# Inverse norms of q and k in the attention layers: a power on GpSimd in place of ScalarE's logarithm and exponential

### What is the reference?

```python
def l2norm(t):
    return t / jnp.clip(jnp.linalg.norm(t, axis=-1, keepdims=True), 1e-12)
...
def rotary_xpos(q, k):
    ...
    q = q * cos * scale + rotate_half(q) * sin * scale
    k = k * cos / scale + rotate_half(k) * sin / scale
    return (q, k)
...
def _layer(x, wqkv, qs, ksc, wo, lg, lb, w1, b1, w2, b2):
    b, n, _ = x.shape
    h = shift_token(x)
    qkv = h @ wqkv
    q, k, v = jnp.split(qkv, 3, axis=-1)
    ...
    q = l2norm(q) * qs
    k = l2norm(k) * ksc
    q, k = rotary_xpos(q, k)
    o = local_attention(q, k, v)
    o = o.transpose(0, 2, 1, 3).reshape(b, n, INNER)
    x = x + o @ wo
    h = shift_token(x)
    mu = h.mean(-1, keepdims=True)
    var = h.var(-1, keepdims=True)
    h = (h - mu) / jnp.sqrt(var + 1e-05) * lg + lb
    h = h @ w1 + b1
    a, g = jnp.split(h, 2, axis=-1)
    h = a * jax.nn.gelu(g, approximate=False)
    x = x + h @ w2 + b2
    return x
```

### What was edited?

ss is first held at 1e-24 or above by VectorE, in place, right after the sums; then GpSimd raises it to the power -0.5 with a tensor_tensor operation against a tile of -0.5 and writes rc. This stands in GpSimd's list between the addition that makes ck and the multiplication that makes krn. ScalarE's Ln (with a tile of 1e-30 as bias) and Exp, the tile rr and VectorE's later min with 1e12 are gone. The clip now stands in VectorE's list directly behind the sums of unit k+1, ahead of norm, value_chunk and add_to_z. The row maximum and the next sums wait for the power.

```diff
--- before.py
+++ after.py
@@ -624,7 +624,7 @@
 W1C = 2 * KH * P
 UPC = W1C + 2 * KH + 2
 MASKED = -1e30
-TINY = 1e-30
+TINY = 1e-24
 DV = DH + 1
 TURNS = LAYERS * BATCH
 UNITS = TURNS * TILES
@@ -645,7 +645,6 @@
     mask_f = sb("mask_f", [P, 2, P])
     mask = sb("mask", [P, 2, PAIRS, P], BF16)
     ident16 = sb("ident16", [P, P], BF16)
-    tiny = sb("tiny", [P, 1])
     loads = ((base, "rot_base"), (gain, "qk_gain"), (mask_f, "mask"), (wqkv, "wqkv"), (wo, "wo"), (w2, "w2"), (b2, "b2"), (up, "up"))
     with nc.Block() as block:
         @block.sync
@@ -653,7 +652,7 @@
             for dst, name in loads:
                 sp.dma_start(dst[tuple([slice(None)] * len(dst.shape))], dram[name]).then_inc(S.load, 16)
     return dict(S=S, wqkv=wqkv, wo=wo, w2=w2, b2=b2, up=up, base=base, gain=gain, tab=tab, mask_f=mask_f, mask=mask,
-                ident16=ident16, tiny=tiny, loads=len(loads))
+                ident16=ident16, loads=len(loads))
 
 
 def at_least(eng, sem, count):
@@ -674,13 +673,13 @@
     with ExitStack() as ctx:
         sb = lambda n, s, t=F32: ctx.enter_context(nc.sbuf_tensor(f"a1_{n}", s, t))
         pb = lambda n, k: ctx.enter_context(nc.psum_tensor(f"a1_{n}", [P, k, 512], F32))
-        S = semaphores(nc, ctx, "a1", "own zT hT_half hT proj_q proj_k proj_v sq_q sq_k rot_q rot_k ss_q ss_k ln rn clip qr kr krn "
+        S = semaphores(nc, ctx, "a1", "own zT hT_half hT proj_q proj_k proj_v sq_q sq_k rot_q rot_k ss_q ss_k clip rn qr kr krn "
                        "qt kt qT kT v sim0 sim1 mraw max0 max1 exp0 exp1 pt0 pt1 PT0 PT1 av rinv o ot oT wo z_att shift fst fvar "
                        "frs fn fnt fnT up gate value gelu hid down z_ffn b2 skew0 skew1 skew2 skew3")
         hT = sb("hT", [P, SEQ + 1])
         ft = sb("ft", [P, TILES, D])
         sq = sb("sq", [P, 2, INNER1])
-        ss, rr, rc = sb("ss", [P, 2 * HEADS]), sb("rr", [P, 2 * HEADS]), sb("rc", [P, 2, 2 * HEADS])
+        ss, rc = sb("ss", [P, 2 * HEADS]), sb("rc", [P, 2, 2 * HEADS])
         cq, sq_rot = sb("cq", [P, INNER1]), sb("sq_rot", [P, INNER1])
         ck, sk_rot = sb("ck", [P, INNER1]), sb("sk_rot", [P, INNER1])
         qr, krn = sb("qr", [P, INNER1]), sb("krn", [P, INNER1])
@@ -704,7 +703,6 @@
                 dve.memset(kT[:, :, 0:WINDOW], 0.0).then_inc(P_, 1)
                 dve.memset(v[:, :, :, DH:DV], 1.0).then_inc(P_, 1)
                 dve.memset(v_skew[0:WINDOW, 0, :, :], 0.0).then_inc(P_, 1)
-                dve.memset(w["tiny"][:, :], TINY).then_inc(P_, 1)
                 dve.wait_ge(w["S"].load, w["loads"] * 16)
                 dve.tensor_copy(w["mask"][:, :, :, :], spread(w["mask_f"][:, :, :], 2, PAIRS)).then_inc(P_, 1)
                 dve.tensor_copy(w["ident16"][:, :], con["ident"]).then_inc(P_, 1)
@@ -928,13 +926,6 @@
                     at_least(act, summed, k)
                     act.activation(sq[:, i, :], psA[:, i, :], ACT.Square).then_inc(sem, 1)
 
-            def inverse_norms(k):
-                act.wait_ge(S.ss_q, k + 1)
-                act.wait_ge(S.ss_k, k + 1)
-                at_least(act, S.clip, k)
-                step(act, act.activation(rr[:, :], ss[:, :], ACT.Ln, bias=w["tiny"][:, :]), S.ln, k + 1)
-                act.activation(rr[:, :], rr[:, :], ACT.Exp, scale=-0.5).then_inc(S.rn, 1)
-
             def exponentials(k, r):
                 act.wait_ge(mx[r], k + 1)
                 at_least(act, pt[r], k)
@@ -1006,8 +997,6 @@
                     gate_chunk(n - 1, 2)
                 if is_unit(k):
                     copy_probabilities(k, 0)
-                if is_unit(k + 1):
-                    inverse_norms(k + 1)
                 if is_unit(k):
                     copy_probabilities(k, 1)
                 if j == 1 and is_turn(n - 1):
@@ -1024,7 +1013,6 @@
             load_ln_exp(nc, act)
             copy_z(0)
             squares(0)
-            inverse_norms(0)
             copy_qk(0)
             for n in range(TURNS + 1):
                 for j in range(TILES):
@@ -1039,6 +1027,9 @@
                 pool.wait_ge(S.rot_k, k + 1)
                 step(pool, pool.tensor_tensor(ck[:, :], ck[:, :], sk_rot[:, :], ALU.add), S.kr, k + 1)
                 pool.wait_ge(S.clip, k + 1)
+                at_least(pool, ex[0], k - 1)
+                at_least(pool, ex[1], k - 1)
+                step(pool, pool.tensor_tensor(rc[:, k % 2, :], ss[:, :], con["mhalf"][:, 0:2 * HEADS], ALU.pow), S.rn, k + 1)
                 at_least(pool, S.kt, k)
                 pool.tensor_tensor(heads(krn[:, :]), heads(ck[:, :]), spread(rc[:, k % 2, HEADS:2 * HEADS], 2, DH),
                                    ALU.mult).then_inc(S.krn, 1)
@@ -1083,16 +1074,13 @@
             def sum_squares(k, i):
                 made, sem = ((S.sq_q, S.ss_q), (S.sq_k, S.ss_k))[i]
                 dve.wait_ge(made, k + 1)
-                at_least(dve, S.ln, k)
+                at_least(dve, S.rn, k)
                 dve.tensor_reduce(ss[:, i * HEADS:(i + 1) * HEADS], heads(sq[:, i, :]), AX.X, ALU.add).then_inc(sem, 1)
 
             def clip(k):
-                dve.wait_ge(S.rn, k + 1)
-                if k >= 2:
-                    dve.wait_ge(S.krn, k - 1)
-                    dve.wait_ge(ex[0], k - 1)
-                    dve.wait_ge(ex[1], k - 1)
-                dve.tensor_scalar(rc[:, k % 2, :], rr[:, :], 1e12, None, ALU.min).then_inc(S.clip, 1)
+                dve.wait_ge(S.ss_q, k + 1)
+                dve.wait_ge(S.ss_k, k + 1)
+                dve.tensor_scalar(ss[:, :], ss[:, :], TINY, None, ALU.max).then_inc(S.clip, 1)
 
             def copy_v(k):
                 j = k % TILES
@@ -1102,7 +1090,7 @@
 
             def row_max(k, r):
                 dve.wait_ge(sim[r], k + 1)
-                dve.wait_ge(S.clip, k + 1)
+                dve.wait_ge(S.rn, k + 1)
                 at_least(dve, ex[r], k)
                 step(dve, dve.tensor_reduce(mraw[:, r, :], psS[:, r, :].rearrange("p (h c) -> p h c", h=PAIRS), AX.X,
                                             ALU.max, negate=True), S.mraw, 2 * k + r + 1)
@@ -1166,6 +1154,7 @@
                     rotate(k + 1, 1)
                     sum_squares(k + 1, 1)
                     sum_squares(k + 1, 0)
+                    clip(k + 1)
                 if j == 1 and is_turn(n - 1):
                     norm(n - 1)
                 if j == 0 and is_turn(n - 2):
@@ -1174,8 +1163,6 @@
                     value_chunk(n - 1, 0)
                 if j == 3 and is_turn(n - 1):
                     value_chunk(n - 1, 2)
-                if is_unit(k + 1):
-                    clip(k + 1)
                 if j == 0 and is_turn(n - 1):
                     add_to_z(n - 1, psF[:, 0, :], S.wo, S.z_att)
                 if j == 2 and is_turn(n - 1):
```

### What does the profiler show before the change?

One profiled execution on the slowest core, in us unless ns is written; L12 is line 12 of the kernel. 1 busy time (PEld: TensorE's weight loads), 2 busy tenths in 40 slices (PEclk: granted clock), 3 DMA queues, 4 the chain that ended last, 5 costly groups with the idle time before them and its releaser, 6 DMA issues. The chain is left out here.

```text
span 2164.8 us, 30944 instructions
## 1 busy us (share of the span) xinstructions
PE 1486.0 (69%) x9867; PEld 950.5 (44%) x9931; DVE 1216.3 (56%) x3172; ACT 992.6 (46%) x2106; POOL 718.5 (33%) x738
## 2 busy tenths in 40 slices
PE   3478782667786777786677786641788788854485
PEld 1244441445464455564455564430343344323374
DVE  5788865555655555655555655415655555542274
ACT  5555535445655555655555555514322222223252
POOL 1578783222222222222222222203222221225465
PEclk9577765788988888988888988865787777855698
DMA  1000002010100100100000100006000000000320
GB/s 45 1 1 1 1 1 81 18 23 19 23 17 15 23 21 19 23 17 15 23 21 18 23 17 16 20 5 207 5 5 5 5 5 0 0 0 35 99 66 17
DMA packets 44998, 51.73 MB, mean 24 GB/s; under 512 B 21025, under 2 KB 32163, under 8 KB 44722
## 3 DMA queue, kind: packets, MB, share of 16 engines
q1 hardware_dynamic: 42066, 43.53, 7.6%
q0 software_dynamic: 2784, 6.35, 0.9%
HBM read 17.15 MB, written 11.97 MB: 13 GB/s over the span
## 5 line engine op out<-in xcount | busy, mean ns | idle before, releaser
L943 ACT ACTIVATE a_prob<-a_psS,a_nmax,a_rc 128x128 f32<-128x128 f32 x512 | 193.4, 465 | 171.1 <-DVE a_nmax L1109 170.9
L1038 POOL TENSOR_TENSOR a_qr<-a_cq,a_sq_rot 128x512 f32<-128x512 f32 x64 | 81.4, 1271 | 479.4 <-DVE a_sq_rot L1081 479.4
L770 PE MATMUL a_psA<-s_wqkv,a_hT 128*128 128x512 f32 x384 | 184.8, 618 | 1.4 <-ACT a_hT L975 1.4
L1116 DVE RECIPROCAL a_rinv<-a_psA 128x8 f32<-128x8 f32 x64 | 13.3, 207 | 259.7 <-PE a_psA L828 259.7
L844 PE MATMUL a_psT<-con_sb,a_fn 128*128 128x128 f32 x64 | 17.8, 434 | 164.9 <-DVE a_fn L1138 164.9
L950 ACT COPY a_probT<-a_psS 128x512 f32<-128x512 f32 x128 | 76.7, 600 | 113.1 <-PE a_psS L805 113.1
L1107 DVE TENSOR_REDUCE a_mraw<-a_psS 128x4 f32<-128x512 f32 x128 | 88.5, 692 | 59.4 <-PE a_psS L788 59.4
L1495 POOL TENSOR_TENSOR s_Cdec<-s_dec,s_xc 64x512 f32<-64x512 f32 x32 | 42.6, 1330 | 222.4 <-ACT s_dec L1463 222.4
L427 POOL TENSOR_TENSOR s_root<-s_ss,con_sb 128x4 f32<-128x4 f32 x104 | 104.7, 1007 | 30.7 <-DVE s_ss L384 27.4
L859 PE MATMUL a_psT<-a_fnT,s_up 128*128 128x512 f32 x192 | 96.9, 630 | 25.1 <-DVE a_hid L1146 24.2
L520 PE MATMUL s_psY<-s_hC,con_sb 128*128 128x320 f32 x208 | 110.7, 638 | 0.0
(11 more groups left out here) (278 smaller groups left out, 4107.5 us busy)
## 6 DMA issues: line engine op xcount, KB each, us to landing
a_v_skew<-a_v SPq DMA_DIRECT2D x112, 130.0 KB, 2.3
by_expert<-s_pad SPq DMA_DIRECT2D x1, 5050.5 KB, 30.0
e_blk<-by_expert SPq DMA_DIRECT2D x39, 129.5 KB, 2.1
s_wts<-ew SPq DMA_DIRECT2D x8, 515.0 KB, 8.6
a_ft<-y_tok SPq DMA_DIRECT2D x16, 128.0 KB
s_xin<-xn_tok SPq DMA_DIRECT2D x8, 256.0 KB, 2.3
a_ft<-y_tok SPq DMA_DIRECT2D x16, 127.0 KB
s_wqkv<-wqkv SPq DMA_DIRECT2D x1, 1536.0 KB, 7.9
```

The lines of the kernel that those rows point to most:

```text
L770: pe.matmul(psA[:, i, :], h, w["wqkv"][:, layer(n), i, :], start=True, stop=True).then_inc(sem, 1)
L943: last = act.activation(prob[:, r, p, :], psS[:, r, p * P:(p + 1) * P], ACT.Exp, bias=nmax[:, r, p:p + 1], scale=rc[:, k % 2, h:h + 1])
L1038: pool.tensor_tensor(qr[:, :], cq[:, :], sq_rot[:, :], ALU.add).then_inc(S.qr, 1)
```

### What were the times without the change?

| | before |
|---|---|
| median of 3 runs | 2166.6 us |
| the profiled execution's own time | 2166.59 us |
| its span in the profile | 2164.8 us |
| mean granted TensorE clock | 0.793 of full speed |
| busy: TensorE / VectorE / ScalarE / GpSimd | 1486.0 / 1216.3 / 992.6 / 718.5 us |
| attention layers | about 380 to 1400 us of the span |
| in that stretch busy: TensorE / VectorE / ScalarE / GpSimd | 749.4 / 569.6 / 554.5 / 259.6 us of 1020 us |

### What happened to the run time?

Run time went up by 3.0%.

The kernel after the change takes 2232.2 us (median of 4 runs, 2229.2 to 2233.1) beside 2166.4 us before: ratio 1.0299, 95% interval 1.0283 to 1.0316, or 66 us more. The profiled execution has a span of 2230.7 us beside 2164.8 us.

What follows compares the result with a forecast made beforehand. The prediction took TensorE's waits for krn, made on GpSimd, to bound the attention layers. Onto 2166.4 us before, 47 us for later krn, 5 us for VectorE's clip and a few us for the clock gave 2221 us, range 2203 to 2242.

Steps and rivals of the forecast that it cites:

- The path: TensorE's k transposes wait for krn in a turn's fourth unit, 19 times over the stage, 25.0 us before the change.
- 19 places: Where TensorE already stood idle for krn before the change; each was to come 2.5 us later, 47 us together.
- The power's length: On GpSimd ahead of krn: 16 columns take 3.5 us, by an estimated slope of 0.21 us a column.
- the term of 47 us: TensorE's added wait for krn: a start 2.5 us later, counted 19 times over the stage.
- Later by how much, and where: krn starts near 18.8 instead of 16.33 on the fourth unit's timeline, 2.5 us later, and so each of 19 times.
- The first unit of a turn: With its project_out, a wait or other work hides part of a krn delay there; no cost given.
- The third unit: krn had 2.5 us of room and would end at about 1005.5, just in time for its use at 1005.55.
- The clip: On VectorE ahead of norm and value_chunk: about 0.2 us in two units of each of 15 turns, 5 us.
- ScalarE: Without Ln and Exp it gets back some 0.6 us a unit, off the path.
- The clock: TensorE's longer idle time may lower its clock for the output matmuls: a few us more.
- The strongest way to the other side: The power takes 1.1 us for 16 columns, krn starts as before, 2165 us; same 0.03, faster 0.03.

### Why the prediction held, and where its steps were off

The main cause is the time that the power takes on GpSimd, 2.91 us for 128x16, in series between the end of ck and the start of krn. TensorE's k transposes wait for krn, and the output matmuls and the next unit's scores stand behind them. That is the mechanism that was forecast. It was tried on one chip, with ft (the tile that holds the feed-forward's input) moved to the end of SBUF in all three changed kernels. With the power replaced by a 0.22 us product and nothing else of the change undone the kernel took 2158.9 us; with the power in place, 2228.1 us. With only k's half of it (1.65 us) ahead of krn it took 2187.5 us, although GpSimd then had more to do. The kernel before took 2167.5 us there. So what counts is krn's start, not GpSimd's load, nor the clip's place, nor ScalarE's relief.

Step by step:

- **The path.** Forecast: the norm chain decides in the fourth unit of a turn and in the first turn, 19 places. The traces bear this out. In the fourth unit krn's lateness went one for one into the time (1.97 us, krn starting 3.17 us after ck instead of 1.20). At the five places of the start and the first turn krn starts 3.17 us after ck instead of 0.76, 2.41 us later, and the k transposes fall back by 12.4 us, 2.5 us in the mean, though by 1.4 to 4.2 us in the single ones. The 14 + 5 places give 14 x 1.97 + 5 x 2.41 = 40 us.
- **The power's length.** Forecast: 3.5 us, from a mean of 1.87 us for 8 columns. It is 2.91 us. The group of 20 powers of 8 columns mixes two lengths: its median is 1.64 us and its longest 2.74 us, and the powers cut in half here took 1.65 and 1.64 us. From 1.02 us for 4 and 1.64 us for 8 columns the slope is 0.16 us a column, and 16 columns come to 2.9 us. So the power was taken 0.6 us too long, and the term of 47 us was 7 us too large.
- **Later by how much, and where.** Forecast: one delay of 2.5 us for all 19 places. It was 1.97 us in the fourth units and 2.41 us in the first turn. The old chain was not the same everywhere: krn started 0.76 us after ck in the first turn and 1.20 us in the fourth units, which the row of one unit did not show.
- **The first unit of a turn.** This is the step that missed. Forecast: a wait or other work hides part of a delay there, and the sum had nothing for it. krn is 2.4 us later than it was, its room was 1.4 us, TensorE now waits 0.85 us for it, and the k transposes come 1.15 us later in a steady turn. Over the 15 first units behind the first turn this makes 20.6 us. In the changed kernel it was not given back in the next unit, where the transfers that fill ft took 11.1 us instead of 10.1. With ft at another address they took 10.1 us again and the second unit gave back 0.81 us, but the turn stayed 68.2 us long: in the 10 us behind the fourth unit's wait the time at the lower clock grew from 3.4 to about 6 us.
- **The third unit.** Forecast: krn just in time. krn ended 0.8 us ahead of its use, since the power is shorter than thought.
- **The clip.** Forecast: 5 us for its place ahead of norm (the normalisation of the feed-forward's input) and value_chunk. From the end of the sums to the end of norm it is 1.55 us instead of 1.36, and the second and third unit together lose 0.29 us a turn, 4 us in all. That fits, though no run undid the clip's place alone.
- **ScalarE.** Forecast: some 0.6 us a unit back, off the path. It is 27 us of busy time in 64 units, 0.4 us each. With the power's time taken out and all else of the change kept, the kernel was 9 us faster than before; more than that ScalarE's relief did not bring.
- **The clock.** Forecast: a few us. In the changed kernel no net loss shows: over 13 steady turns the granted clock is 0.88 after and 0.87 before. It does matter for what a saving is worth: with ft moved, VectorE waited 15.5 us less for its transfers and the kernel gained at most some 4 us. During each turn's 10 us wait for norm, and shortly behind the 2.85 us wait for krn, the granted clock falls to 0.50; the row below is from the wait for norm. The Trainium skill, "TensorE: Matmul & The Clock Gate", section "What's actually happening", gives 1.2 GHz as the clock of an idle or cold TensorE; the trace agrees, half of 2.4 GHz being the granted 0.50.

The busy time of TensorE, its weight loads, VectorE, ScalarE and GpSimd, and then the granted clock, in 10 us of which the first 5.7 belong to a wait for norm (the kernel after):

```profile
1025.00:1035.00 10.00, 2.93 (x13) 2.54 (x14) 5.45 (x17) 1.26 (x2) 7.43 (x5) 0.50 0.11 27
```

Added up place by place from the two timelines, the k transposes of the last unit stand 66 us behind: 40.0 us from the 19 forecast places, 20.6 us from the first units, 3.5 us from the second and third units, and 2.0 us that were there when the stage began, in code that is the same. The forecast was 2221 us and the measurement 2232.2 us. A term 7 us too large hid part of the 20.6 us left out; that the number came within 11 us is in part luck: these two errors stand against each other.

The strongest way to the other side, that the power would cost little more for 16 columns than for 4, is refuted by the profile: 2.91 us for 16 columns beside 1.02 us for 4.

### What carries over to other kernels?

Before small work moves to an idle engine, ask what stands behind it in that engine's list: GpSimd was busy a quarter of the time here, yet 2.91 us in series ahead of krn cost 66 us, and putting the half that krn needs first won back 40 us. Count also the places that had a little room: 1.4 us of room against a delay of 2.4 us cost some 20 us here. Take the length of an operation from the median of one form, not from a mean that mixes instances of two lengths, and read the old slack in each place of the cycle, not in one. Where TensorE falls to its lower clock in every turn, as here, a saved microsecond may bring less than one.

### What did the runs show of the hardware that was not expected?

- A power on GpSimd took about 0.16 us more for each column of 128 partitions: 0.88, 1.02, 1.64 and 2.91 us for 3, 4, 8 and 16 columns (some of 8 columns took 2.74), where a product of the same 128x16 shape took 0.22 us.
- Three SBUF-to-SBUF transfers into ft, 1023 pieces of 256 bytes together, took 10.1 us with ft at bytes 113728, 193280 or 193376 of a partition, and 11.1 us at 113696, in every turn. Only addresses differ between the changed kernel with 11.1 us and the one with 10.1 us. At 113696 about 220 pieces of a turn took 20 ns or more, some 67 of them 28 ns; elsewhere 11 to 51 did, and most took 18 ns. What is bad about that address stays open; being 32 bytes off a multiple of 64 is not enough.
- Most of these 10 us belongs to one transfer. The one over all 128 partitions has 512 pieces, the one over 127 partitions has 508, and the third has 3. In most turns the first 512 pieces start within 0.7 us, and the other 511 follow about 15 to 16 ns apart, over 7.4 to 8.1 us. No run changed how they are cut.
- The turn of this pipeline kept its length when a wait in it shrank by 1.0 us (68.3 and 68.2 us), while TensorE spent more of it at the lower clock (granted 0.85 instead of 0.88).
